# Attention with the exponentials as stationary operand and V with a column of ones as moving operand

**Trace summary.** The page is one execution under the profiler, slowest core; times in us unless marked ns, Lnnn a source line. Parts: engine busy times, 40 slices in busy tenths (PEclk is TensorE's granted clock), DMA queues, the critical chain, the costliest instruction groups (busy, mean ns, idle before and its releaser), DMA issues.

```text
span 5005.2 us, 63525 instructions; the slowest of 8 cores (4960.6 to 5005.2 us)
## 1 busy us (share of the span) xinstructions
PE 4826.8 (96%) x22896; PEld 2220.3 (44%) x22896; DVE 2763.6 (55%) x4038; ACT 974.5 (19%) x1489; POOL 161.6 (3%) x274
## 2 busy tenths in 40 slices
PE   5799999999999999999999998999999999999999
PEld 3444444444444444444444443444444444444444
DVE  4420488865555555555555554555766774333666
ACT  2300000011111111111111111221101125887000
POOL 0000000000000000000000000000010000000000
PEclk9889999999999999999999999999999999999999
DMA  7541355555555656555555557658686774111886
GB/s 129 91 74 28 59 106 107 110 109 104 109 106 100 112 105 112 106 100 109 105 111 103 107 107 168 162 134 202 152 213 155 174 167 108 37 37 39 195 196 166
DMA packets 163423, 589.71 MB, mean 118 GB/s; under 512 B 29840, under 2 KB 88976, under 8 KB 135728
## 3 DMA queue, kind: packets, MB, share of 16 engines
q0 software_dynamic: 41344, 410.67, 46.1%
q1 hardware_dynamic: 121776, 174.99, 10.8%
HBM read 850.24 MB, written 106.56 MB: 191 GB/s over the span
## 4 chain that ended last, share of the span: by engine, by line
PE 91%; DMA 4%; issue 2%; ACT 2%; DVE 1%; ACTq 0%; POOL 0%; DVEq 0%; POOLq 0%
PE PS L521 76%; PE PS L482 5%; PE PS L471 5%; PE PS L563 2%; PE PS L585 2%; PE PS L586 2%; DMA RAW<-wd 2%; DMA RG<-h_hbm 1%; DMA SUMS<-x_tiles 1%; ACT RG L720 1%; PE PS L457 1%; ACT SUMS L709 0%; DVE SUMS L749 0%; ACT RG L618 0%; DVE bnst L739 0%
## 5 line engine op out<-in xcount | busy, mean ns | idle before, releaser
L521 PE MATMUL PS<-RG,SUMS 128*128 128x512 bf16 x12880 | 2819.4, 380 | 44.9 <-DVE SUMS L788 25.0
L521 PEld LDWEIGHTS PS<-RG,SUMS 128*128 128x128 bf16 x12880 | 1261.6, 98 | 1572.8 <-issue 60.4
L521 PE MATMUL PS<-RG,RAW 128*128 128x512 bf16 x5152 | 1144.6, 380 | 4.5 <-DVE RG L810 4.5
L521 PEld LDWEIGHTS PS<-RG,RAW 128*128 128x128 bf16 x5152 | 504.7, 98 | 614.8 <-issue 8.9
L788 DVE TENSOR_TENSOR SUMS<-RAW 128x2048 bf16<-128x2048 bf16 (+2 forms) x182 | 200.4, 1101 | 447.6 <-DMA RAW<-wg 234.4
L896 DVE TENSOR_TENSOR EA<-PS,EA 128x512 f32<-128x512 f32 x182 | 125.7, 691 | 510.3 <-ACT EA L665 510.3
L661 ACT ACTIVATE EA<-PS 128x512 f32<-128x512 f32 x182 | 108.3, 595 | 1499.0 <-PE PS L521 1485.4
L900 DVE TENSOR_TENSOR EA<-EA 128x512 f32<-128x512 f32 x182 | 125.9, 692 | 378.9 <-ACT EA L667 378.9
L720 ACT ACTIVATE RG<-PS 128x1024 bf16<-128x1024 f32 (+3 forms) x384 | 297.2, 806 | 58.4 <-PE PS L563 53.6
L665 ACT ACTIVATE EA<-PS 128x512 f32<-128x512 f32 x182 | 108.7, 597 | 968.1 <-PE PS L521 951.3
L585 PE MATMUL PS<-RG,ones_t 128*128 128x512 bf16 (+3 forms) x768 | 239.9, 326 | 0.0
(11 more groups left out here) (82 smaller groups left out, 2598.2 us busy)
## 6 DMA issues: line engine op xcount, KB each, us to landing
RAW<-wg POOLq DMA_DIRECT2D x43, 2048.0 KB, 15.9
RAW<-wu POOLq DMA_DIRECT2D x43, 2048.0 KB, 15.9
RAW<-wd POOLq DMA_DIRECT2D x48, 1408.0 KB, 10.8
h_hbm<-RG SPq DMA_DIRECT2D x43, 896.0 KB, 4.3
RAW<-wq POOLq DMA_DIRECT2D x16, 2048.0 KB, 16.0
p_hbm<-RAW SPq DMA_DIRECT2D x64, 512.0 KB, 2.9
RAW<-wo POOLq DMA_DIRECT2D x16, 2048.0 KB, 14.4
RAW<-p_hbm SPq DMA_DIRECT2D x48, 512.0 KB, 3.7
```

The costliest lines, as they stand in the source:

```text
L521: mm = eng.matmul(bank((7 * J + k) % 8), lhs[:, c * 128:(c + 1) * 128], opnd(k, u), start=(c == 0), stop=(c == nchunk(J) - 1))
```

**Old kernel.**

- time, median of 2 (lowest to highest): 4995.82 us (4984.54 to 5007.09)
- the profiled execution's own time: 5006.81 us
- its span, slowest core (all cores): 5005.2 us (4960.6 to 5005.2)
- granted TensorE clock, cores: 0.984 to 0.991
- TensorE matmul busy: 4826.8 us (96%)
- VectorE busy: 2763.6 us (55%)
- ScalarE busy: 974.5 us (19%)
- chain that ended last: TensorE: 91% of the span

**Task.**

```
xn = layernorm(x)                        # x: [4, 2048, 4096]
q, k, v = xn @ Wq, xn @ Wk, xn @ Wv      # 32 query heads, 8 key/value heads, head size 128
q, k = rope(q), rope(k)
scores = einsum('bhqd,bhkd->bhqk', q, k_h) / sqrt(128)     # each k/v head serves 4 query heads
scores = where(causal, finfo.min, scores)                  # keys after the query are masked
attn = softmax(scores, axis=-1)
ctx = einsum('bhqk,bhkd->bhqd', attn, v_h)
s = ctx.reshape(b, t, 4096) @ Wo
g = silu(ffn(xn))                        # gate, up and down with 11008 inner channels
return x + s * g
```

**Change tried.** In `weighted`, the block of exponentials of 128 keys by 128 queries becomes the stationary operand, and V's 128 columns with a 129th of ones are moved past it, so the result has queries on the partitions and the sum of the exponentials in column 128; each 128 queries have a matmul of their own. VectorE makes the reciprocal of the four sums of a group and multiplies the result with it into SBUF (`normal`), TensorE transposes the four blocks back into PSUM (`turn`), and VectorE copies them to the context block (`keep`). The matmuls with ones and ScalarE's Ln and Exp (`one_over`) are gone. V is loaded into rows of 130 elements, whose column 128 VectorE sets to one at the start.

```diff
@@ -127,7 +127,6 @@
         PSb = PS.bitcast(BF16)
         EAb = EA.bitcast(BF16)
         RGf = RG.bitcast(F32)
-        SUMf = SUMS.bitcast(F32)
 
         def reg(k):
             return RG[:, k * REG:k * REG + 16 * KB]
@@ -211,14 +210,31 @@
         def kbuf(kvh):
             if kvh == 0:
                 return reg(4)[:, 7 * 512:11 * 512]
-            o = (kvh % 2) * 4096
+            o = (kvh % 2) * 5120
             return EAb[:, o:o + 2048]
 
         def vbuf(kvh):
-            if kvh == 0:
-                return reg(5)[:, 7 * 512:11 * 512]
-            o = (kvh % 2) * 4096 + 2048
-            return EAb[:, o:o + 2048]
+            o = (kvh % 2) * 5120 + 2048
+            flat = reg(5)[:, 7 * 512:7 * 512 + 2080] if kvh == 0 else EAb[:, o:o + 2080]
+            return flat.rearrange("p (j c) -> p j c", c=130)
+
+        def acc(G, i):
+            o = (4 + 2 * (G % 2)) * 512 + i * 256
+            return PS[:, o:o + 129]
+
+        def accs(G):
+            o = (4 + 2 * (G % 2)) * 512
+            return PS[:, o:o + 1024].rearrange("p (i c) -> p i c", c=256)
+
+        def ctr(G):
+            o = 2 * ((4 + 2 * (G % 2)) * 512)
+            return PSb[:, o:o + 2048].rearrange("p (i c) -> p i c", c=512)[:, :, 320:448]
+
+        def recip(G):
+            return stats[:, (G % 2) * 8:(G % 2) * 8 + 4]
+
+        def cq(G):
+            return SUMS[:, 2 * 2048 + (G % 2) * 2048:2 * 2048 + (G % 2) * 2048 + 512]
 
         def key_at(j):
             return (j // 2) * 128 + (0 if j % 2 else 1024)
@@ -228,9 +244,6 @@
 
         def ptp(n):
             return tail2(n % 7)
-
-        def rbc(G):
-            return SUMf[:, 2 * 1024 + (G % 2) * 1024:2 * 1024 + (G % 2) * 1024 + 512]
 
         def ctx_blk(h, g):
             k = {(0, 0): 1, (0, 1): 3, (1, 0): 2, (1, 1): 0}[h % 2, g]
@@ -381,7 +394,8 @@
 
             def kv_load(kvh):
                 eng.dma_start(kbuf(kvh), k_hbm[kvh, :, :]).then_inc(kv_in[kvh % 2], 16)
-                eng.dma_start(vbuf(kvh), v_hbm[kvh, :, :]).then_inc(kv_in[kvh % 2], 16)
+                eng.dma_start(vbuf(kvh)[:, :, 0:128],
+                              v_hbm[kvh, :, :].rearrange("p (j d) -> p j d", d=128)).then_inc(kv_in[kvh % 2], 16)
 
             def q_load(h):
                 eng.dma_start(qbuf(h), q_hbm[h, :, :]).then_inc(q_in[h % 2], 16)
@@ -570,29 +584,45 @@
                 ql = skip(g, jp)
                 if n == 0:
                     eng.wait_ge(S["ac_e"], 3 * (J_O - 1) + 3)
+                    eng.wait_ge(S["dv_one"], 3)
                 if masked(g, jp):
                     eng.wait_ge(S["dv_mask"], masks_upto(h, g, jp))
                 else:
                     eng.wait_ge(S["ac_exp"], n + 1)
                 if jp == 0 and G >= 2:
                     eng.wait_ge(S["dv_ctx"], G - 1)
-                last = 2 * len(pairs(g)) - 1
-                bs = 4 + 2 * (G % 2)
+                last = len(pairs(g)) - 1
                 for m in range(2):
-                    j = 2 * jp + m
-                    vo = (j // 2 + (0 if j % 2 else 8)) * 128
-                    pt = ptp(n)[:, m * 512 + ql:(m + 1) * 512]
-                    eng.matmul(PS[:, bs * 512 + ql:(bs + 1) * 512], ones_t[:], pt, start=(j == 0), stop=(j == last))
-                    mm = eng.matmul(PS[:, (bs + 1) * 512 + ql:(bs + 2) * 512], vbuf(h // 4)[:, vo:vo + 128], pt,
-                                    start=(j == 0), stop=(j == last))
+                    vo = jp + (0 if m else 8)
+                    for i in range(ql // 128, 4):
+                        mm = eng.matmul(acc(G, i), ptp(n)[:, m * 512 + i * 128:m * 512 + (i + 1) * 128],
+                                        vbuf(h // 4)[:, vo, 0:129],
+                                        start=(jp == 0 and m == 0 and i % 2 == 0),
+                                        stop=(m == 1 and i % 2 == 1 and jp == (i if g == 0 else 4 + i)))
                 mm.then_inc(S["pe_pv"], 1)
+
+            def turn(n):
+                if n < 0:
+                    return
+                h, g, jp = STREAM[n]
+                if jp < len(pairs(g)) - 1:
+                    return
+                G = 2 * h + g
+                eng.wait_ge(S["dv_nrm"], 2 * G + 2)
+                for i in range(4):
+                    mm = eng.transpose(ctr(G)[:, i, :], cq(G)[:, i * 128:(i + 1) * 128], iden_t[:])
+                mm.then_inc(S["pe_ctr"], 1)
 
             for n in range(NPAIR):
                 scores(n)
                 if n >= LAG:
                     weighted(n - LAG)
-            for n in range(NPAIR - LAG, NPAIR):
-                weighted(n)
+                turn(n - LAG - 3)
+            for n in range(NPAIR, NPAIR + LAG):
+                weighted(n - LAG)
+                turn(n - LAG - 3)
+            for n in range(NPAIR - 3, NPAIR):
+                turn(n)
 
             for J in range(J_O, NJ):
                 job(J)
@@ -696,20 +726,6 @@
                                        eb(J, EIDX[a, t]), AF.Silu,
                                        scale=sdT_t[:, hc:hc + 1]).then_inc(S["ac_p"], 1)
 
-            def one_over(n):
-                if n < 0:
-                    return
-                h, g, jp = STREAM[n]
-                if jp < len(pairs(g)) - 1:
-                    return
-                G = 2 * h + g
-                eng.wait_ge(S["pe_pv"], n + 1)
-                if G >= 2:
-                    eng.wait_ge(S["dv_ctx"], G - 1)
-                eng.activation(rbc(G), bank(4 + 2 * (G % 2)), AF.Ln).then_inc(S["ac_rbc"], 1)
-                eng.wait_ge(S["ac_rbc"], 2 * G + 1)
-                eng.activation(rbc(G), rbc(G), AF.Exp, scale=-1.0).then_inc(S["ac_rbc"], 1)
-
             for n in range(NPAIR):
                 h, g, jp = STREAM[n]
                 ql = skip(g, jp)
@@ -719,9 +735,6 @@
                 sc = PS[:, ((n + 1) % 2) * 1024:((n + 1) % 2 + 1) * 1024].rearrange("p (c q) -> p c q", q=512)
                 eng.activation(ptp(n).rearrange("p (c q) -> p c q", q=512)[:, :, ql:512], sc[:, :, ql:512],
                                AF.Exp, scale=SCALE).then_inc(S["ac_exp"], 1)
-                one_over(n - LAG - 1)
-            for n in range(NPAIR - LAG - 1, NPAIR):
-                one_over(n)
 
             for J in range(J_O, NJ):
                 copies(J)
@@ -952,10 +965,20 @@
                 eng.tensor_mul(block_p, block_p,
                                mask_t.rearrange("p (c q) -> p c q", q=128)).then_inc(S["dv_mask"], 1)
 
-            def divide(G):
-                h, g = G // 2, G % 2
-                eng.wait_ge(S["ac_rbc"], 2 * G + 2)
-                eng.tensor_mul(ctx_blk(h, g), bank(5 + 2 * (G % 2)), rbc(G)).then_inc(S["dv_ctx"], 1)
+            def normal(n):
+                if n < 0:
+                    return
+                h, g, jp = STREAM[n]
+                if jp < len(pairs(g)) - 1:
+                    return
+                G = 2 * h + g
+                eng.wait_ge(S["pe_pv"], n + 1)
+                eng.reciprocal(recip(G), accs(G)[:, :, 128]).then_inc(S["dv_nrm"], 1)
+                eng.wait_ge(S["dv_nrm"], 2 * G + 1)
+                if G >= 2:
+                    eng.wait_ge(S["pe_ctr"], G - 1)
+                eng.tensor_mul(cq(G).rearrange("p (i d) -> p i d", d=128), accs(G)[:, :, 0:128],
+                               recip(G).unsqueeze(2).to_broadcast([128, 4, 128])).then_inc(S["dv_nrm"], 1)
 
             def head_sums(c):
                 eng.wait_ge(S["dv_ctx"], 4 * (c + 1))
@@ -966,23 +989,33 @@
                 eng.tensor_sub(opnd(2, c), opnd(2, c), opnd(1, c)).then_inc(S["dv_cs"], 1)
                 eng.tensor_sub(opnd(3, c), opnd(3, c), opnd(0, c)).then_inc(S["dv_cs"], 1)
 
-            def group_end(n):
+            def keep(n):
                 if n < 0:
                     return
                 h, g, jp = STREAM[n]
-                if jp == len(pairs(g)) - 1:
-                    divide(2 * h + g)
-                    if h % 2 and g:
-                        head_sums(h // 2)
-                    if h == 24 and g:
-                        for k in range(5):
-                            sums(J_O, k)
-
+                if jp < len(pairs(g)) - 1:
+                    return
+                G = 2 * h + g
+                eng.wait_ge(S["pe_ctr"], G + 1)
+                eng.tensor_copy(ctx_blk(h, g).rearrange("p (i q) -> p i q", q=128), ctr(G)).then_inc(S["dv_ctx"], 1)
+                if h % 2 and g:
+                    head_sums(h // 2)
+                if h == 24 and g:
+                    for k in range(5):
+                        sums(J_O, k)
+
+            eng.memset(vbuf(0)[:, :, 128:129], 1.0).then_inc(S["dv_one"], 1)
+            eng.wait_ge(S["ac_p"], 128)
+            eng.memset(vbuf(1)[:, :, 128:129], 1.0).then_inc(S["dv_one"], 1)
+            eng.memset(vbuf(2)[:, :, 128:129], 1.0).then_inc(S["dv_one"], 1)
             for n in range(NPAIR):
+                normal(n - LAG - 1)
                 mask(n)
-                group_end(n - LAG - 1)
```

(7 more changed lines are left out.)

**Estimate beforehand.** ScalarE's exponentials were to bound attention: about 298 us, plus 29 us of score waits and some 6 us for head sums, about 335 us. That is 90 us less, 4996 to 4906 us, 8 in 10 between 4885 and 4942.

**Outcome.** Change in run time: -1.4%.

The kernel after takes 0.9861 of the time before, 95% interval 0.9832 to 0.9889. On the 4995.82 us of before that is 4926 us, 69 us less (55 to 84 us). The profiled execution took 4935.53 us; its slowest core is core 0, with 4933.7 us. In some executions of either kernel one die runs at a much lower clock from early on and takes some per cent longer; ratios, lengths and rows here come from executions or cores without that.

What follows compares the result with a forecast made beforehand.

Steps and rivals of the forecast that it cites:

- Short matmuls with hidden loads at 55 ns: Attention, TensorE: 128-column matmuls with a new load each take 55 ns; TensorE stops being the limit if loads stay hidden.
- TensorE's 265 us: Attention: per head 4.4 us of short matmuls and transposes plus about 3.9 us of score matmuls, over 32 heads.
- The feared case: Attention: each short matmul waits for its load (98 ns), then streams (55 ns); time 5086 us; slower by over 2%: 0.04.
- ScalarE's exponentials as the new floor, about 298 us: Attention: both reciprocal passes leave ScalarE, 77 us plus 5.8 us idle; the exponentials stay and set the floor.
- The waits that stay: Attention, ScalarE: twice per head a 1024-wide exponential after a short one waits 0.45 us for scores, 29 us in all.
- head sums on VectorE: Attention: VectorE's head sums delay the new normalization, some 6 us.
- VectorE's added work and the transposes off the path: Attention: VectorE's reciprocal and copy fit in its idle time; the transposes come three pairs after their sums.
- The whole time, 90 us less: Whole kernel: attention falls from about 425 to about 335 us, so 4996 becomes 4906 us.
- the sum for one core: Attention: 298 us of exponentials, 29 us of score waits and some 6 us for head sums make about 335 us.

**Why the prediction was right, and where its sizes were off.**

The main cause of the gain: in attention TensorE and ScalarE were both nearly full (busy 395 and 365 of 431 us), and the change relieved both at once, TensorE of the matmuls with ones, ScalarE of the Ln and Exp passes. V's own product got no shorter: a head streams 72 matmuls of 129 columns, 9288 in all, where it had 24 of 384 on average, 9216. Attention went from 431.1 to 347.2 us from first to last score matmul, 83.9 us, and the whole span of a core at clock 0.990 from 4961 to 4876.5 us. Relief of one engine gives about a third of that: with most ones matmuls left out attention took 406.5 us (24.6 less), with ScalarE's reciprocal passes left out and nothing in their place it took 401.5 us (29.6 less), with both left out and the old orientation kept (V stationary, exponentials moving) 350.8 us (80.3 less). The two single gains make 54 us; the joint one is 80 us, because whichever engine is left full keeps the other waiting through the two score buffers.

Point by point:

- **Short matmuls with hidden loads at 55 ns: right.** With a load of 98 ns each, 28 in a row took 1.75 us, 57 ns each. TensorE all but left the path: with half of these matmuls gone too, 63 us of work, attention was only 6.1 us shorter. (The forecast called the short matmuls about 60% of TensorE's 265 us; by its own terms, 4.4 of 8.3 us per head, they are 53%, and nothing hangs on it.) The feared case, in which each matmul waits for its load and the stage lasts 515 us, did not come. The Trainium skill, "TensorE: Matmul & The Clock Gate", section "Back-to-back issue gap", gives a sustained spacing of about 81 ns for 128 columns. By the trace it is 57 ns, and the trace decides; by the page's figure the 2304 matmuls would have taken an estimated 187 us instead of 131.
- **ScalarE's exponentials as the new floor, about 298 us: right.** They took 297 us before and 294 us after. Two passes of 0.63 us per group put back on ScalarE, on data that nobody waits for, made attention 65.7 us longer; with slack on ScalarE it would have been far less.
- **The waits that stay: right in kind, a little too small.** Predicted were two of 0.45 us per head, from the score buffers, and 6 us in all for head sums on VectorE. Measured were 0.50 and 0.51 us, and a third of 0.19 us before a 256-wide exponential, where TensorE's scores come last; no row shows the head sums as the cause. That the two score buffers make these waits is read from the order of the instructions; no run had more buffers. ScalarE idled 48.7 us where the forecast had 35, 14 us more, while the exponentials took 4 us less than forecast. This is the first mis-sized term, and it covers the 6 us by which attention's gain of 84 us fell short of 90.
- **VectorE's added work and the transposes off the path: right.** The old orientation without any of them, without the division and without most of the ones matmuls took 350.8 us, the change 347.2 us. After the change VectorE's multiplications are 44.3 us, copies 27.0 us and 4-wide reciprocals 11.4 us in a stage of 347 us.
- **The whole time, 90 us less: too much.** Measured were 69 us, with an interval from 55 to 84 us: 4926 us against a forecast of 4906, inside its range of 4885 to 4942. The sum was made for one core, and the time is that of the slowest of eight. The distance from the quickest to the slowest core was 57 us in the profiled execution of the change (core 4 at clock 0.990 needed 4876.5 us, core 0 at 0.979 needed 4933.7 us) and 45 us before (4960.6 to 5005.2). The scores of the slowest core before (core 7) and of the slowest after (core 0):

```profile
L563 PE MATMUL PS<-MISC,EA x672: 216/351/379, 4236.8 to 4608.8; 128*128 128x512 bf16 x112, 128*128 128x256 bf16 x56
L563 PE MATMUL PS<-MISC,RG x96: 216/376/634, 4178.0 to 4235.8; 128*128 128x512 bf16 x48, 128*128 128x384 bf16 x16, 128*128 128x256 bf16 x16, 128*128 128x128 bf16 x16
```

```profile
L577 PE MATMUL PS<-MISC,EA x630: 216/326/634, 4226.8 to 4526.2; 128*128 128x512 bf16 x74, 128*128 128x256 bf16 x28, 128*128 128x384 bf16 x28, 128*128 128x128 bf16 x28
L577 PE MATMUL PS<-MISC,RG x90: 216/326/634, 4178.7 to 4226.3; 128*128 128x512 bf16 x42, 128*128 128x384 bf16 x16, 128*128 128x256 bf16 x16, 128*128 128x128 bf16 x16
```

  On these two the first score starts at the same time (4178.0 and 4178.7 us), and attention is 83.3 us shorter (430.8 to 347.5), yet the span is only 71.5 us shorter (5005.2 to 4933.7). What is missing lies behind attention, in the Wo jobs: from the last score to the end it is 396.4 us on the slowest core before and 407.5 us on the slowest after. Two stretches at the end of core 0 after, then the last stretch of core 4 after and of core 7 before:

```profile
4840.00:4860.00 20.00, 19.89 (x92) 9.01 (x93) 11.96 (x17) 1.79 (x3) 0.53 (x1) 1.00 0.83 201
4880.00:4900.00 20.00, 19.91 (x76) 8.27 (x76) 12.94 (x18) 1.19 (x2) 0.00 (x0) 0.81 0.17 62
```

```profile
4750.00:4870.00 120.00, 120.00 (x558) 54.41 (x557) 77.93 (x105) 8.96 (x15) 1.59 (x3) 1.00 0.68 173
```

```profile
4800.00:5000.00 200.00, 200.00 (x927) 90.49 (x925) 132.26 (x176) 14.34 (x24) 3.17 (x6) 1.00 0.76 180
```

  The granted clock of core 0 fell from 1.00 (the 2.4 GHz level) to 0.81 near 4860 us, after TensorE had been busy without a break (19.89 of 20 us), and 76 matmuls ran in 20 us where it had been 92; the other two cores kept 1.00 to the end, and core 4 needs 395.8 us from its last score to the end. Cores 0 and 1 of the kernel after show this, and none of the eight before. Ahead of attention the slowest core (first fence) is 45 us behind the quickest (second fence), as the windows of the kernel after show:

```profile
140.00:240.00 100.00, 77.63 (x439) 41.56 (x444) 46.38 (x77) 32.63 (x49) 3.70 (x7) 0.78 0.50 82
240.00:600.00 360.00, 355.16 (x1580) 160.78 (x1610) 82.41 (x124) 15.41 (x25) 6.35 (x12) 0.95 0.33 60
```

```profile
140.00:240.00 100.00, 74.76 (x485) 40.96 (x486) 47.71 (x78) 37.30 (x56) 4.22 (x8) 0.90 0.47 85
240.00:600.00 360.00, 355.49 (x1638) 160.57 (x1637) 103.39 (x134) 11.34 (x19) 5.83 (x11) 0.99 0.31 59
```

  The slower core had a granted clock of 0.78 and 0.95 of full speed (the 2.4 GHz level) where the quicker one had 0.90 and 0.99, in a part that the change does not touch: its first job started at 607.0 us against 584.3. But this spread exists in the kernel before as well (584.5 to 611.8 us for the same start), and so takes nothing from the gain. In the sum for one core, then, two terms were missing or too small: the waits above, and a clock that falls on the slowest core behind attention, 11 us in this execution. Whether the change has any part in that fall was not tried and stays open; one execution of each kernel was profiled, and the interval hardly parts 69 us from 84.

Why not simply move the reciprocal to VectorE and keep the orientation? That was run: no change in time (0.9994 of the time before, interval 0.9976 to 1.0013). With the sums in every partition a group's reciprocal is 128x512 and took 3.35 us, ahead of the masks in VectorE's queue; with queries on the partitions it is 128x4 and took 0.18 us. The Trainium skill, "VectorE: DVE Perf Modes", section "First, the fixed hardware budget", says that the reciprocal is an iterative divide with a repeat count. The trace agrees in kind: 3352 ns for a 512-wide one against 692 ns for a multiplication of the same size.

**What to carry to other kernels.**

Where two engines are both nearly full in a stage and hand buffers to each other, relief of one can be worth a fraction of the work taken from it (here 24.6 of about 96 us, and 29.6 of 77 us); look for a change that relieves both, and work out the new floor from the engine that stays full plus the waits between the two. The busy share alone does not tell which engine sets the pace: after the change TensorE was still busy for 88% of the stage, and 63 us less work on it gave 6 us. Leave work out of one engine, or add some to it, and measure. Putting the sum of a softmax on the partitions, by a column of ones in the moving operand, removes the ones matmuls and makes the reciprocal 4 columns wide instead of 512. A gain worked out for one core is not yet the gain of the slowest of eight: compare the slowest cores stage by stage, ahead of the change, in it and behind it, before saying where the rest went.

**What the runs showed of the hardware.**

- A matmul of 128 to 129 columns with its own 128x128 weight load every time, in the full array: 57 ns each over 28, though a single load's record is 98 ns long. Eleven of 128 columns took 0.77 us, 55 ns each. The load does not show in the spacing.
- VectorE's reciprocal of 128x512 f32 from PSUM: 3352 ns; of 128x4: 178 ns. That is 6.2 ns for each further column ((3352 - 178) / 508).
- Records of short matmuls overlap: eight in a row take 0.61 to 0.62 us, so their starts are about 57 ns apart, and each record is 220 ns long. Waits of TensorE shorter than the difference, an estimated 0.16 us, then do not show as idle time: it counted 26.7 us idle before scores on core 4 before the change, and about as much, 26.8 us, after it, although taking 63 us of work from it then gave only 6 us.
- The granted clock fell on two of eight cores late in an execution, near 4860 us, from 1.00 to between 0.81 and 0.83, with TensorE busy throughout before it. The other six cores took 395.7 to 395.9 us from the last score to the end, and these two 407.5 and 405.3 us.
